# Delta-rule scan on eight Trainium2 cores: state as the stationary operand, 128-row operands for the solved triangles, all Gram steps ahead of the scan

## The diff under test

Keys and values are turned by VectorE in 32 x 32 blocks, no longer by TensorE. All 16 Gram steps run ahead of the scan; their products use only the four diagonal tiles of the array, and are stored with both heads' columns (256 KB a step, before 128 KB). The triangles are solved in place, by a forward elimination of 14 outer products and additions. The solved triangles are loaded from DRAM into 128-row block-diagonal matrices over buffers that GpSimd clears in the stage before; `apply_solved` and `prepare` become matmuls over all 128 rows. The decay moves into the addend that GpSimd fills. In `advance` the state is the stationary operand and one 48-column operand gives both the next state (turned) and the outputs, so `read` is gone and VectorE turns the sum with a transpose instead of the multiplication by the decay. Shown are the new and the kept lines of the core of the diff; the lines taken away are in the listing above, and loads of tables, semaphores and allocations are mostly left out.

```diff
+                for tile in zeroed_late:
+                    nc.gpsimd.memset(tile[:], 0.0)
+                pool.wait_ge(spilled, 2 * 16)
+                nc.gpsimd.memset(c["x"][:], 0.0)
                 for k in range(len(steps)):
...
                     nc.vector.reciprocal(ratio[:], tables[:, K_READ]).then_inc(tables_step, 1)
                     dve.wait_ge(tables_step, 6)
                     nc.vector.tensor_tensor(ratio[:], ratio[:], tables[:, K_WRITE], ALU.mult).then_inc(tables_step, 1)
+                    dve.wait_ge(tables_step, 7)
+                    of_chunks = ratio[:].rearrange("p (m t) -> p m t", t=CHUNK)
+                    nc.vector.tensor_tensor(of_chunks, of_chunks, ends[:].unsqueeze(2).broadcast_to(of_chunks.shape), ALU.mult).then_inc(tables_step, 1)
                 decays()
...
+                    for half in range(2):
+                        part = slice(half * C, (half + 1) * C)
+                        sp.dma_start(lanes[half * P // 2:(half + 1) * P // 2, n % 2, z],
+                                     dram["delta_gram"][step].rearrange("a (r s) t -> (a r) s t", r=QUADS)[:, part, part]
+                                     ).then_inc(lanes_loaded[n % 2], 16)
...
+                def load_solved(b):
+                    sp.wait_ge(solve_stored, (2 * b // STEPS_OF_UNIT + 1) * 16)
+                    if b >= 2:
+                        sp.wait_ge(applied, PAIRS_OF_STEP * (b - 1))
+                    for tile in range(CT):
+                        of_lanes = dram["delta_solved"][2 * b + tile].rearrange("(k a r) (s t) -> k r s a t", k=2, r=QUADS, s=C)
+                        for half in range(2):
+                            for r in range(QUADS):
+                                at = slice(W * r + C * half, W * r + C * half + C)
+                                sp.dma_start(spread[b % 2][at, tile, :, at], of_lanes[half, r]).then_inc(solved_loaded[b % 2], 16)
...
             def _(pe):
                 def gram_of(step):
...
+                    pe.wait_ge(masked, 2 * (step + 1))
+                    if step >= 2:
+                        pe.wait_ge(mix_ready, step - 1)
+                    for g in range(STEP_GROUPS):
+                        for r in range(QUADS):
+                            part = slice(W * r, W * r + W)
+                            mm = nc.tensor.matmul(banks[part, GRAM[step % 2] + g // 4, tokens(g % 4, P)], k_write[part, step % 2, tokens(g, W)],
+                                                  moving[part, step % 2, g].rearrange("p h w t -> p (h w t)"), start=True, stop=True,
+                                                  tile_position=(W * r, W * r))
                     mm.then_inc(gram_ready, 1)
...
+                def apply_solved(j):
+                    b = j // PAIRS_OF_STEP
+                    if j % PAIRS_OF_STEP == 0:
+                        pe.wait_ge(solved_loaded[b % 2], (b // 2 + 1) * T_LOADS)
+                        pe.wait_ge(k_turned, 2 * (b + 1))
+                        pe.wait_ge(v_turned, 2 * (b + 1))
+                    if j >= 2:
+                        pe.wait_ge(uw_ready, QUADS * (j - 1))
+                    for place in range(PAIR_GROUPS):
+                        group = j * PAIR_GROUPS + place
+                        for tile in range(CT):
+                            for h in range(2):
+                                to = banks[:, APPLY[j % 2], place * P:(place + 1) * P].rearrange("p (w x d) -> p w x d", w=2, d=C)[:, :, tile * 2 + h]
+                                at = group * W + h * C
+                                mm = nc.tensor.matmul(to, spread[b % 2][:, tile, group % STEP_GROUPS * 2 + h], kv[:, :, tile, at:at + C],
+                                                      start=True, stop=True)
+                    mm.then_inc(applied, 1)
...
+                def prepare(group):
+                    j, place = divmod(group, PAIR_GROUPS)
+                    i, g = divmod(group, GROUPS_OF_BLOCK)
+                    if place == 0:
+                        pe.wait_ge(uw_ready, QUADS * (j + 1))
+                        if j >= 2:
+                            pe.wait_ge(o_ready, PAIR_GROUPS * (j - 1))
+                    if g == 0:
+                        pe.wait_ge(movers_ready, 3 * (i + 1))
+                    if group == 2:
+                        pe.wait_ge(mix_ready, STEPS)
                     for w in range(2):
...
+                        for tile in range(CT):
+                            for h in range(2):
+                                to = banks[:, group % WORK, (w * CT + tile) * 2 * COLS:(w * CT + tile + 1) * 2 * COLS].rearrange(
+                                    "p (a x i) -> p x a i", a=2, x=3)
+                                mm = nc.tensor.matmul(to[:, 0:3:2] if h == 0 else to[:, 1:3], uw[:, j % 2, place, w, tile, h],
+                                                      movers[:, i % MOVER_RING, tile, g * 2 + h].rearrange("p x (a i) -> p x a i", a=2),
+                                                      start=w == tile == h == 0, stop=True, skip_group_check=True)
+                    mm.then_inc(group_ready, 1)
...
                 def advance(chunk):
...
                     pe.wait_ge(state_ready, chunk + 1)
                     if half == 0:
                         pe.wait_ge(step_ready, group + 1)
                     for tile in range(CT):
+                        at = (CT + tile) * 2 * COLS + half * COLS
+                        for r in range(QUADS):
                             part = slice(W * r, W * r + W)
+                            mm = nc.tensor.matmul(banks[part, group % WORK, at:at + COLS], state[part, chunk % 4, tile],
+                                                  steps_of_state[part, group % WORK, tile, half], start=False, stop=True, skip_group_check=True,
                                                   tile_position=(W * r, W * r))
                     mm.then_inc(sums_ready, 1)
...
+                for step in range(STEPS):
                     gram_of(step)
+                for j in range(2):
+                    apply_solved(j)
                 for group in range(2):
                     prepare(group)
+                for j in range(PAIRS_OF_SCAN):
+                    advance(4 * j)
+                    if j + 2 < PAIRS_OF_SCAN:
+                        apply_solved(j + 2)
+                    advance(4 * j + 1)
+                    if j + 1 < PAIRS_OF_SCAN:
+                        prepare(2 * j + 2)
+                    advance(4 * j + 2)
+                    if j + 1 < PAIRS_OF_SCAN:
+                        prepare(2 * j + 3)
+                    advance(4 * j + 3)
...
+                def spread_uw(j):
+                    act.wait_ge(applied, j + 1)
+                    if j >= 2:
+                        act.wait_ge(group_ready, PAIR_GROUPS * (j - 1))
+                    for r in range(QUADS):
+                        part = slice(W * r, W * r + W)
+                        to = uw[part, j % 2].rearrange("p g w c h (x d) -> p (g w c) (h x) d", d=C)[:, :, 2 * r:2 * r + QUADS * 2 + 2:QUADS * 2 + 1]
+                        source = banks[part, APPLY[j % 2], 0:2 * P].rearrange("p (a h d) -> p a h d", h=2, d=C)
+                        nc.scalar.activation(to, source, ACT.Copy).then_inc(uw_ready, 1)
...
+                def fill_movers(i):
+                    pool.wait_ge(k_turned, 2 * (i // 2 + 1))
+                    pool.wait_ge(mix_ready, 2 * (i // 2 + 1))
+                    if i >= MOVER_RING:
+                        pool.wait_ge(group_ready, GROUPS_OF_BLOCK * (i - MOVER_RING + 1))
+                    slot = i % MOVER_RING
+                    rows = kv[:, 0, :, tokens(i, P)].rearrange("p c (x d) -> p c x d", d=C)
+                    at = slice(i % 2 * 2 * GROUPS_OF_BLOCK, (i % 2 + 1) * 2 * GROUPS_OF_BLOCK)
+                    for half in range(2):
+                        scale = ratio[:, half, :, i // 2, at].unsqueeze(3).broadcast_to([P, CT, 2 * GROUPS_OF_BLOCK, C])
+                        nc.gpsimd.tensor_tensor(movers[:, slot, :, :, 0, half * C:(half + 1) * C], rows, scale, ALU.mult).then_inc(movers_ready, 1)
+                    nc.gpsimd.tensor_copy(movers[:, slot, :, :, 1], mix[:, :, tokens(i, 2 * GROUPS_OF_BLOCK)]).then_inc(movers_ready, 1)
...
+                def turn(step):
+                    at = tokens(step // 2, STEP)
+                    nc.vector.transpose(kv[:, 1, step % 2, at], kv[:, 1, step % 2, at]).then_inc(v_turned, 1)
+                    dve.wait_ge(masked, 2 * (step + 1))
+                    nc.vector.transpose(kv[:, 0, step % 2, at], kv[:, 0, step % 2, at]).then_inc(k_turned, 1)
...
+                        return
+                    if op == 1:
+                        nc.vector.memset(of.rearrange("p z s t -> p z (s t)")[:, :, 0:C * C:C + 1], 1.0).then_inc(solve_step, 1)
+                        return
+                    u = op // 2
+                    shape = [P, STEPS_OF_UNIT, u, C - 1 - u]
```

(119 more changed lines are left out.)

484 lines of the change are left out of this document (142 added, 342 removed).

## What the kernel has to compute

```python
q, k, v = (causal_dwconv_silu(x @ W) for W in (Wq, Wk, Wv))     # T = 2048, D = 256
Q, Kh, V = l2n(heads(q)), l2n(heads(k)), heads(v)               # [B*16, T, 16]
alpha = clip(sigmoid(x @ Wa + ba), 0.1, 1.0); beta = sigmoid(x @ Wb + bb)
def step(S, inp):                                               # S: [B*16, 16, 16]
    qt, kt, vt, at, bt = inp
    err = vt - einsum('bij,bi->bj', S, kt)
    S = at * S + bt * (kt[:, :, None] * err[:, None, :])
    return S, einsum('bij,bi->bj', S, qt)
_, O = lax.scan(step, S0, (Q, Kh, V, alpha, beta))              # then RMS norm, gate, @ Wo
```

## Where the time went without the edit

| | |
|---|---|
| time, median of 3 runs | 1363.52 us (1362.16 to 1368.01) |
| span of the profiled execution (core 0, the slowest) | 1355.4 us; the other cores 1338.6 to 1351.7 us |
| mean granted TensorE clock, core 0 | 0.776 |
| busy: TensorE matmuls, weight loads, VectorE, ScalarE, GpSimd | 998.9, 499.9, 652.0, 570.4, 242.6 us |
| instructions | 31735, of them 13868 matmuls |

### Profiler output for the unedited kernel

One profiled execution on the slowest core, in us unless ns is written; L12 is line 12 of the kernel. 1 busy time (PEld: TensorE's weight loads), 2 busy tenths in 40 slices (PEclk: granted clock), 3 DMA queues, 4 the chain that ended last, 5 costly groups with the idle time before them and its releaser, 6 DMA issues. The chain is left out here.

```text
span 1355.4 us, 31735 instructions; the slowest of 8 cores (1338.6 to 1355.4 us)
## 1 busy us (share of the span) xinstructions
PE 998.9 (74%) x13868; PEld 499.9 (37%) x13868; DVE 652.0 (48%) x1104; ACT 570.4 (42%) x825; POOL 242.6 (18%) x227
## 2 busy tenths in 40 slices
PE   5789923338778777777677888999278898889546
PEld 2333312237667676764232233442022222222111
DVE  4435972344134251113644533969765555555223
ACT  4466764322323212114446634447325454554322
POOL 0000520323222121110001121727400000000002
PEclk9789965555555555556987999999669999999877
DMA  4014004540321202030101001000143333330120
GB/s 130 2 33 156 0 10 83 86 81 21 54 56 34 43 4 50 5 81 2 62 5 35 0 0 47 13 1 0 38 106 92 89 89 80 89 86 28 53 73 16
DMA packets 106722, 65.50 MB, mean 48 GB/s; under 512 B 75552, under 2 KB 91440, under 8 KB 105904
## 3 DMA queue, kind: packets, MB, share of 16 engines
q1 hardware_dynamic: 106064, 63.36, 19.6%
q0 software_dynamic: 512, 0.02, 0.0%
HBM read 29.89 MB, written 13.77 MB: 32 GB/s over the span
## 5 line engine op out<-in xcount | busy, mean ns | idle before, releaser
L1362 DVE TENSOR_REDUCE att_heads_maxima<-att_heads_peek 128x1 f32<-128x1024 f32 x119 | 145.7, 1224 | 114.5 <-PE att_heads_peek L1271 114.5
L1346 ACT ACTIVATE att_heads_probs<-att_heads_scores 128x1024 f32<-128x1024 f32 x128 | 130.5, 1024 | 156.1 <-PE att_heads_scores L1293 156.1
L1293 PE MATMUL att_heads_scores<-att_heads_q,att_heads_k 128*128 128x512 f16 (+1 forms) x512 | 134.1, 386 | 2.4 <-DVE att_heads_maxima L1362 2.4
L2302 DVE TENSOR_TENSOR delta_scan_state<-delta_scan_work,delta_scan_decays 128x64 f32<-128x64 f32 x127 | 28.5, 224 | 222.2 <-PE delta_scan_work L2054 221.9
L2154 ACT ACTIVATE delta_scan_halves<-delta_scan_work,delta_scan_parity 128x64 f32<-128x64 f32 x128 | 33.3, 311 | 219.9 <-PE delta_scan_work L2067 219.9
L1271 PE MATMUL att_heads_peek<-att_heads_k,att_heads_q 112*128 112x512 f16 x238 | 73.2, 389 | 51.2 <-DVE att_heads_maxima L1362 26.0
L2035 PE MATMUL delta_scan_work<-delta_scan_uw,delta_scan_movers 32*32 32x32 f32 x2048 | 89.3, 240 | 7.2 <-issue 7.2
L2035 PEld LDWEIGHTS delta_scan_work<-delta_scan_uw,delta_scan_movers 32*32 32x32 f32 x2048 | 89.8, 145 | 11.6 <-issue 8.7
L2037 PE MATMUL delta_scan_work<-delta_scan_movers,delta_scan_uw 32*32 32x64 f32 x1024 | 88.6, 298 | 3.9 <-issue 3.9
L2028 PE MATMUL delta_scan_work<-delta_scan_movers,delta_scan_uw 32*32 32x128 f32 x1024 | 75.2, 413 | 17.2 <-ACT delta_scan_halves L2154 9.2
L1293 PEld LDWEIGHTS att_heads_scores<-att_heads_q,att_heads_k 128*128 128x128 f16 (+1 forms) x512 | 45.3, 99 | 103.4 <-issue 50.3
(11 more groups left out here) (292 smaller groups left out, 1931.8 us busy)
## 6 DMA issues: line engine op xcount, KB each, us to landing
att_heads_k<-att_hel_k SPq DMA_DIRECT2D x96, 128.0 KB, 2.4
delta_scan_tables<-delta_tables SPq DMA_DIRECT2D x48, 128.0 KB
ffn_experts<-in_expert SPq DMA_DIRECT2D x2, 2056.0 KB
att_o<-att_heads_out_copy SPq DMA_DIRECT2D x16, 256.0 KB, 2.4
att_heads_q<-att_hel_q SPq DMA_DIRECT2D x96, 32.0 KB, 1.9
att_heads_k<-att_dot_k SPq DMA_DIRECT2D x48, 64.0 KB, 2.3
main_x<-in_x SPq DMA_DIRECT2D x4, 512.0 KB, 10.6
delta_kept_x<-main_x SPq DMA_DIRECT2D x1, 2048.0 KB, 8.0
```

Source lines behind the costliest of these rows:

```text
L1293: mm = nc.tensor.matmul(scores[:, t % 2, j], k[0:rows, slot, number, tile * P:(tile + 1) * P], q[0:rows, slot, number], start=number == 1, ...
L1346: nc.scalar.activation(probs[:, t % PROBS], scores[:, t % 2], ACT.Exp, scale=LOGIT_SCALE).then_inc(probs_ready, 1)
L1362: nc.vector.tensor_reduce(maxima[:, tile, part:part + 1], flat(peek_place(g)), AX.X, ALU.max).then_inc(peek_read, 1)
```

## Forecast, written ahead of the run

TensorE's instruction count was taken to bound the scan. Scan 62 us shorter, start 38 us later: 24 us less at the low clock, about 98 at the high; likeliest 48 less, 1315 us, range 1235 to 1370.

## On the chip

Change in run time: +10.9%.

The changed kernel took 1514.55 us (median of 4 runs, 1510.23 to 1521.0), 1.1095 times the kernel before (95% interval 1.1051 to 1.1139): 11% slower, outside the predicted range and on the other side. Matmul records fell from 13868 to 7162, and TensorE's busy time rose from 998.9 to 1180.3 us.

What follows compares the result with a forecast made beforehand.

Steps and rivals of the forecast that it cites:

- the price of a whole-array record: Scan, `apply_solved` and `prepare`: about 1.8 ns a column, 0.115 us for 64 or 32 columns, 5.5 us for 48 records.
- the period: Scan, four chunks: 5.5 us whole-array records, 1.9 us `advance`, 0.6 us bare round trip, together 8.0 us; 5.7 at higher clock.
- The forecast's sum for the low clock: Whole kernel: scan 62 us shorter, start 38 us later, so 24 us less than before.
- clock gain: Scan: wide matmuls may lift the clock, giving 182 us, 136 us less; chance somewhat under half.
- The slow way that was named: Gram steps at 10 us, unoverlapped weight loads: scan starts near 378 us, lasts 320, about 1440 us; slower 0.14.
- The number of records: Scan: TensorE bound by instructions, one each 31 ns; records of four chunks fall from about 320 to 112.
- The start: Before the scan: sixteen Gram steps instead of ten precede it, so it starts at about 338 us, 38 us later.
- a step and 8 us: Before the scan: 7.5 us a Gram step, for more DMA packets, and 8 us for the first operands.
- The 6.7 us a step that the forecast started from: Gram steps of the kernel before: consecutive products began 6.7 us apart.
- the 55.6 us of waits: Gram steps of the kernel before: waits read as showing that the table loads pace the products.
- The state's round trip: Scan: bare once in four chunks, about 0.6 us.
- VectorE's turns and solves: VectorE: the shorter elimination hides behind the Gram steps, and the turns fit into its idle time.

## Afterwards

### Why the prediction was wrong

**Main cause.** The scan grew from 318 to 406 us because each f32 matmul over the whole array costs the load of its 128 stationary columns. At 1.2 GHz that is 0.23 us a record, two records a matmul, whether 32 or 64 columns are streamed. The 1472 such records within the scan, those of `prepare` and `apply_solved`, which make its operands, take 337 us of the 406. With the operands of `prepare` in bfloat16 the clock stayed at 0.50, its records for one group of tokens took 0.61 us in place of 3.68, the scan 216 us and the kernel 1329 us in place of 1515 (one run). When `prepare` alone was cut into four 32 x 32 matmuls over the diagonal blocks, where alone its stationary matrix has values, the kernel took 1332 us, 3% less than the kernel before; a part of that gain came with a higher clock. When `apply_solved` used 64 stationary columns in place of 128, and so left half of its outputs at zero, its 16 records took 1.92 us in place of 3.62, with the rows, the streamed columns and the number of records the same.

**The step that failed: the price of a whole-array record.** The prediction took four 128-column f32 records in 1.11 us as a price of 1.8 ns for each streamed column, and put 0.115 us for records that stream 64 columns, and the same for those with 32, as bound by their weight load. But those four were transposes, which both streamed and loaded 128 columns; their 0.22 us apart could not say which of the two set the pace. In the changed kernel it is the load. So 48 records cost 10.9 us for four chunks and not 5.5, and the period was 13.1 us, not 8.0 (or 5.7): 406 us of scan, not 256. The forecast's sum for the low clock was 1339.5 us (24 us less than before), and the kernel took 175 us more: 150 us of a longer scan and 31 us of a later start, less some 6 us elsewhere, most of them behind the scan. The remaining 24 us to the predicted 1315 us were a part of a clock gain that did not come. The Trainium skill ("TensorE: Matmul & The Clock Gate", section "LDWEIGHTS (loading the stationary operand)") says that the load's time goes with the columns, not with the rows, at columns / 1.2 in nanoseconds: 107 ns for 128. The part on the columns agrees here (0.120 us for 64, 0.226 for 128); the rows were 128 in both, so no run here tests them. The figure comes near only at the high clock, where 16 records took 1.97 us, 0.12 each; at 1.2 GHz they cost twice that.

**The slow way that was named.** The prediction named one way to a slower kernel: whole-array weight loads that do not overlap with matmuls, which make the period some 10 us, and slower Gram steps, 1440 us in all. The period was longer still, 13.1 us, but for another reason. The loads do overlap: 32 more streamed columns add 0.06 us to 16 records (3.62 and 3.68 us). It is the load alone that is so long. The time named for it was still 75 us too low.

**The clock.** It was given somewhat under an even chance of rising, for wide matmuls. In the changed scan it stayed at 0.50 with TensorE busy for 97% of the time. It rose to 0.78 on average when `prepare` went by small tiles, and stayed at 0.50 with `prepare` in bfloat16. What decides it was not found.

**The number of records.** The prediction read the scan before as bound by it, about 31 ns each. That fits: with the matmuls of both stages cut into tiles the scan again ran at 31.5 ns a record, with 63 us of waits that the profile gives no releaser for. What makes that rate was not tested. But removing records gains only what their replacements do not cost: about 320 records of 31 ns were 10 us for four chunks, and 48 of the 112 that came in their place cost 10.9 us alone.

**The start.** Forecast at 338 us, measured 368.8. Of the 31 us between them, 20 are one gap of 27.2 us between two Gram products, where 32 small loads on SyncE's queue stood in front of the next table loads, and 7 us are a first product that came later (216.6 us, not 209.7). The other steps were 7.7 us apart (7.5 said), which makes 3 us, and the stretch from the last product to the scan took 17.4 us where the forecast allowed 15.5, a step and 8 us. In that stretch the first operands alone took 13.9 us and not 8, by the same price of a record. The 6.7 us a step that the forecast started from was one interval; the ten early products of the kernel before were 7.8 us apart on average (209.7 to 280.3 us), so the larger products cost no time that shows here. That the table loads pace the steps held: one of the 55.6 us of waits read for it was 28.1 us long, while VectorE scaled the first four steps, but the other five were 4.5 to 6.9 us each, and in the changed kernel GpSimd waited 135.2 us for tables, in 16 waits. With the loads moved the kernel took 11 us less (1505.0 against 1516.0 us), so the gap cost less than its length. The order of the loads stood in the diff, and a small load took 0.46 us of that queue in the kernel before (one at 245.73 us): an estimate of 15 us for 32, against the 16 us that they took.

**What held.** The state's round trip was bare once in four chunks (0.37 us; 0.6 said), VectorE's turns and solves hid in its idle time, and what follows the scan changed by about 4 us only.

### What to carry to other kernels

Price a matmul by the longer of its two sides, stationary columns and moving columns, in its own data type; a 128-column f32 matrix with a small moving operand pays for the load alone, and a block-diagonal one is better cut into tiles on the diagonal as long as the count of records does not become the limit. Here the tiles of `prepare` paid, and those of `apply_solved` on top of them did not. To read such a price from a trace, take records where the two sides differ: where both are 128 columns the pace tells nothing of which one set it. Ahead of a chain, look at what stands in front of its loads in the issuing queue, not only at what they carry.

### What the runs showed of the hardware

- An f32 weight load costs about 1.7 ns a column at 1.2 GHz: (0.226 - 0.120) us for 64 columns more. At a granted clock of 1.00 128 columns cost 0.12 us.
- In bfloat16 eight whole-array records with 64 moving columns took 0.61 us at 1.2 GHz, about 53 ns apart by the mean of 241 ns for one: (0.61 - 0.24) / 7. That is the time of 64 columns at one a cycle (53 ns), so the load of 128 columns took no longer and hid behind them. The Trainium skill (the same page, section "Weight-path perf modes — Fast Weight Load (FWL) and DoubleRow") says that the fast load is on for 128 weights of a type other than f32; the two kernels agree, with 0.23 us a record in f32 and 0.053 in bfloat16.
- The granted clock stayed at 0.50 for 406 us with matmuls in flight for 97% of the time, and was higher (0.78) in a scan with 85% (190.36 of 224 us).
